# A wait for the previous slot's landings ahead of every second slot of gathers

## The chip, the core and the metric

The kernel runs on one core of a Trainium2 chip. The core has five engines that run their own instruction streams and meet at semaphores: TensorE (PE in the profile; its weight loads stand apart as PEld), VectorE (DVE), ScalarE (ACT), GpSimd (POOL) and SyncE (SP). 16 DMA engines move data between the chip's main memory (DRAM tensors here) and the core's own memory. The metric is the time on the device in microseconds (us). Before the change the median of three runs is 2221.47 us (2216.68 to 2223.11).

## The reference, cut to what matters

It is one layer of a graph network: 12,500 nodes with 128 numbers each, 200,000 edges sorted by their destination node.

```python
h = relu(layernorm(x))                                  # per node
l1 = linear(h) * node_attr                              # per node: 32 scalars and 32 vectors of 3
w = mlp(bessel(edge_weight) * cutoff(edge_weight))      # per edge: 4 x 32 weights, from 3 small layers
g = l1[src]                                             # per edge: the row of its source node
msg = products of w, g and edge_attr_4                  # per edge: 256 numbers
agg = segment_sum(msg, dst) / max(count, 1)             # per node
l2 = agg @ lin2 * node_attr / 8
alpha = tanh(agg[:, :64] @ alpha_w * node_attr / 8)
out = x + linear(h; sc) * node_attr + alpha * l2        # per node
```

`g = l1[src]` is the gather that this change is about.

## The kernel before, in words

A first stage (about 70 us) computes `l1` for all nodes and writes it to a DRAM table, `lin_table`, of 512 bytes per row. The main stage then goes over the edges. An iteration takes 3072 edges in four **slots** u = 0 to 3 of 768 edges, and a slot is six tiles of 128 edges, one edge per partition. There are 65 whole iterations (0 to 64) and a rest of half a slot (iteration 65). Iterations 1 to 24 also compute the `sc` part of the output (`share` in the code), 25 to 41 do the edges alone, and 42 to 63 also finish those nodes whose sums are complete (`early`). These three kinds are called stages A, B and C here. A last stage finishes the other nodes.

**Gathers.** GpSimd does nothing but the gathers in the main stage. One gather (L967) is one indirect DMA: 128 rows of `lin_table`, picked by 128 indices, into one tile of `lin_g`. A slot needs six of them. `lin_g` has room for four slots, and slot u has its own semaphore `gathered[u]`, which each landed gather raises by 16. In the comments below a slot is counted through all iterations as n = 4i + u. Before a slot's first gather GpSimd waits for `near_ready` (L955): slot n-4, which used the same room, has been summed. Before the third gather it waits for `h2_done` (L962), the second of the three small layers of slot n-1, and before the fifth for `sums_ready` (L965), the second summation of slot n-4. At u = 0 it first waits for the indices (`src_in`, L954). A wait is carried by the instruction that follows it in the program: a `nop`, or a register operation that works out the next wait's value.

**What uses a slot.** The engines work in program order, each with its own lead. In step u of iteration i (slot n):
- TensorE does layer 1 of slot n+3, layer 2 of n+2 (L1005), layer 3 of n+1 (L1015), then the second summation of n-1 (L1037) and the first summation of n (L1027);
- ScalarE does the two activations between the layers (L1136, L1142), then waits for all six landings of slot n+2 and scales the rows (L1154, six instructions), then copies the first sums of n out of PSUM (L1161);
- VectorE adds the second sums of n-2 to the running total `agg` (L1457, two instructions), forms the messages of slot n+1 (`late`, L1398 to L1406), waits for the landings of slot n+2 and multiplies those rows (`products`, L1368, then `columns`, L1376 to L1386). At u = 0 it ends with the basis of the next iteration (L1348, L1352), which layer 1 needs.

So the rows of slot n are first touched two steps before its messages are summed, and the order inside each engine is fixed. SyncE loads indices, distances and the like three iterations at a time ahead. The main loops of GpSimd, ScalarE and VectorE hold three iterations per turn.

Of the kernel before, what the change touches and what calls it, by code (L numbers as in the profile page):

```python
# [46 lines left out]
SLOTS = 4  # L47
# [59 lines left out]
def turn_of(i):  # L107
    return Turn(i, i % RING, i // RING)


def turn_in(t, first, k):

    start = turn_of(first)
    return Turn(RING * t + first, start.phase, t + start.full).ahead(k)
# [8 lines left out]
def gnn_kernel(nc, x, src, dst, sh, dist, node_vec, sc_ws, sc_wv, lin1_ws, lin1_wv,  # L123
# [44 lines left out]
    with ExitStack() as top:  # L168
# [35 lines left out]
        with ExitStack() as st:  # L204
# [3 lines left out]
            def sem(name):  # L208
                return st.enter_context(nc.semaphore(name))
# [424 lines left out]
        with ExitStack() as st:  # L634
# [82 lines left out]
            gathered = [sem(f"gathered{u}") for u in range(SLOTS)]  # L717
# [20 lines left out]
            def held(i):  # L738

                return slice(0, TILES, HALVES) if isinstance(i, int) and i == ITERS else slice(0, TILES)  # L740

            def landed(s, u):

                if isinstance(s.i, int) and s.i == ITERS:
                    return 16 * (TILES * ITERS + PAIRS)
                return 16 * (TILES * RING * s.full + TILES * (s.phase + 1))
# [5 lines left out]
            def slot_tiles(s, u):  # L752

                return lin_g[:, u * TILES:(u + 1) * TILES]
# [5 lines left out]
            def src_loads(s):  # L760

                return 16 * (s.full + (1 if s.phase else 0))
# [54 lines left out]
            with nc.Fori(0, passes):  # L817
                nc.sync.sem_clear(range(sems[0].num, sems[0].num + len(sems)))
                nc.all_engine_barrier()
                with nc.Block() as block:  # L820
# [128 lines left out]
                    @block.gpsimd  # L949
                    def _(pool):  # L950
                        def gather(s, u, first=False):
                            if not first:
                                if u == 0:
                                    pool.wait_ge(src_in[s.phase], src_loads(s))  # L954
                                pool.wait_ge(near_ready, s.i * SLOTS + u - SLOTS + 1)  # L955
                                pool.nop(nofuse=True)
                            rows = slice(0, LAST_ROWS if isinstance(s.i, int) and s.i == ITERS else P)
                            tiles = range(TILES)[held(s.i)]
                            for k, t in enumerate(tiles):
                                if not first and k == 2:  # L960
                                    pool.wait_ge(h2_done, s.i * SLOTS + u)
                                    pool.nop(nofuse=True)  # L962
                                if not first and k == 4:
                                    pool.wait_ge(sums_ready, s.i * SLOTS + u - SLOTS + 1)
                                    pool.nop(nofuse=True)  # L965
                                col = t % HALVES * PAIRS + t // HALVES
                                pool.indirect_dma_start(  # L967
                                    slot_tiles(s, u)[rows, t, :], None, lin_table,
                                    bass.IndirectOffsetOnAxis(ap=src_ix[rows, s.phase, u, col:col + 1], axis=0)).then_inc(gathered[u], 16)

                        for b in range(OB):
                            pool.wait_ge(lin_stored[b], 16 * (len(range(b, STEPS, OB)) + (REST if b == STEPS % OB else 0)))
                        for u in range(SLOTS):
                            gather(turn_of(0), u, first=True)
                        with pool.Fori(0, (ITERS - 2) // RING) as t:
                            for k in range(RING):
                                for u in range(SLOTS):
                                    gather(turn_in(t, 1, k), u)
                        for u in range(SLOTS):
                            gather(turn_of(ITERS - 1), u)  # L980
                        gather(turn_of(ITERS), 0)

                        for u in range(SLOTS):
                            pool.wait_ge(gathered[u], landed(turn_of(ITERS if u == 0 else ITERS - 1), u))
                        pool.dma_reset()
# [682 lines left out]
```

## Time and profile before

| | us |
|---|---|
| median of three runs | 2221.47 (2216.68 to 2223.11) |
| the profiled execution | 2219.37 |
| its span, first to last instruction | 2217.6 |
| busy: PE / DVE / ACT / POOL | 1715.2 / 1762.8 / 1055.3 / 1524.2 |

The profiled execution takes 1.8 us more than its span, and 2.1 us less than the median of the runs. No engine is busy for more than 79% of the span. A busy time counts the instructions themselves. Idle time before an instruction is shown with what ended it: another engine's instruction, a DMA's landing, or "issue" where the engine waited for nothing that the profile shows. For a gather, the instruction's end is not its landing: the instruction ends on GpSimd, and the rows arrive later, which shows only in those who wait for them.

### The profile page before, as it was taken

What the parts mean: (1) busy time and instruction counts of PE and PEld (TensorE: products, weight loads), DVE (VectorE), ACT (ScalarE), POOL (GpSimd) and SP (SyncE); (2) the same over time, 40 slices, a digit from 0 to 9 for tenths busy, and PEclk for the clock granted to TensorE, in tenths of its full rate; (3) what the DMA queues carried; (4) which work ended last, traced back from release to release, by engine and by line L of the source; (5) the groups of instructions that cost most, each with busy time, mean ns of one, the idle gap of its engine ahead of it and who ended that gap; (6) DMA issues with size and microseconds to landing.
All of it is one profiled execution on the core that took longest, in us unless ns stands there. A gap on an engine that the chain in (4) does not pass through costs nothing. (4 is left out here: it accounts for less than half of the span.)

```text
span 2217.6 us, 33478 instructions
## 1 busy us (share of the span) xinstructions
PE 1715.2 (77%) x7969; PEld 1139.5 (51%) x7969; DVE 1762.8 (79%) x4669; ACT 1055.3 (48%) x3049; POOL 1524.2 (69%) x1624
## 2 busy tenths in 40 slices
PE   6578878887878787878776877788687686777777
PEld 5455555555555555545444544455454454545455
DVE  8687788788877878778778777888787787878787
ACT  6454545454555555444444444454454444544443
POOL 7676677676776767677777767776676666766663
PEclk9798888888888889788888888899898898989999
DMA  7433233233323333222222222323323323233232
GB/s 221 94 74 74 60 75 75 71 67 74 75 68 67 77 74 69 54 57 56 56 54 57 57 53 55 69 57 71 70 62 70 72 61 69 67 64 76 58 74 56
DMA packets 347698, 155.72 MB, mean 70 GB/s; under 512 B 237983, under 2 KB 322048, under 8 KB 347584
## 3 DMA queue, kind: packets, MB, share of 16 engines
q0 software_dynamic: 50016, 102.51, 17.7%
q1 hardware_dynamic: 296938, 51.75, 13.2%
q14 instruction: 85, 0.70, 0.1%
q8 instruction: 29, 0.48, 0.1%
q10 hardware_dynamic: 630, 0.29, 0.0%
HBM read 134.27 MB, written 20.15 MB: 70 GB/s over the span
## 5 line engine op out<-in xcount | busy, mean ns | idle before, releaser
L967 POOL DMA_INDIRECT lin_g<-lin_table,src_ix x1563 | 1475.8, 944 | 648.6 <-issue 392.9
L1154 ACT ACTIVATE lin_sh<-lin_g,harm 128x128 f32<-128x128 f32 x1563 | 483.8, 389 | 275.9 <-DMA lin_g<-lin_table,src_ix 275.7
L1037 PE MATMUL ps_sums<-near_sums,far_hot 128*128 128x257 f32 x520 | 200.7, 473 | 350.7 <-DVE agg L1457 350.4
L1027 PE MATMUL ps_near<-msg,onehot 128*64 128x257 f32 x3126 | 468.7, 442 | 0.0
L1015 PE MATMUL ps_w<-w,h 128*128 128x256 f32 x1566 | 449.9, 431 | 0.5 <-DVE msg L1403 0.5
L1015 PEld LDWEIGHTS ps_w<-w,h 128*128 128x128 f32 x1566 | 392.1, 269 | 93.1 <-issue 28.3
L1398 DVE TENSOR_TENSOR msg<-lin_sh,ps_w 128x576 f32<-128x576 f32 (+1 forms) x261 | 195.2, 748 | 246.2 <-PE ps_w L1015 239.7
L996 PE MATMUL ps_h<-rbf,w 32*128 32x192 f32 x1044 | 258.9, 370 | 124.5 <-DVE rbf L1352 123.9
L1027 PEld LDWEIGHTS ps_near<-msg,onehot 128*64 128x64 f32 x3126 | 227.7, 154 | 210.0 <-issue 149.7
L1161 ACT ACTIVATE near_sums<-ps_near 128x257 f32<-128x257 f32 x261 | 100.6, 385 | 488.2 <-PE ps_near L1027 488.0
L1037 PEld LDWEIGHTS ps_sums<-near_sums,far_hot 128*128 128x128 f32 x520 | 106.1, 232 | 409.6 <-issue 398.9
L996 PEld LDWEIGHTS ps_h<-rbf,w 32*128 32x128 f32 x1044 | 175.8, 198 | 207.6 <-issue 170.6
L1005 PE MATMUL ps_h<-h,w 128*128 128x384 f32 x522 | 270.9, 604 | 0.0
L1457 DVE SCALAR_TENSOR_TENSOR agg<-ps_sums,at_lo,agg 128x257 f32 x260 | 124.9, 481 | 157.7 <-issue 156.7
L1136 ACT ACTIVATE h<-ps_h 128x384 f32<-128x384 f32 x261 | 127.7, 489 | 189.2 <-PE ps_h L996 189.1
L1386 DVE TENSOR_REDUCE dot<-lin_sh 128x192 f32<-128x576 f32 (+1 forms) x261 | 209.8, 804 | 0.0
L1368 DVE TENSOR_TENSOR lin_sh<-lin_g,ps_meta 128x576 f32<-128x576 f32 (+1 forms) x261 | 196.5, 753 | 0.8
L1406 DVE TENSOR_TENSOR msg<-w_s,ps_meta 128x576 f32<-128x576 f32 (+1 forms) x261 | 194.3, 745 | 0.0
L1142 ACT ACTIVATE h<-ps_h 128x384 f32<-128x384 f32 x261 | 128.1, 491 | 105.6 <-PE ps_h L1005 100.8
L1383 DVE TENSOR_TENSOR onehot<-iota,ps_meta 128x384 f32<-128x384 f32 (+1 forms) x261 | 142.1, 545 | 0.0
L1457 DVE SCALAR_TENSOR_TENSOR agg<-ps_sums,at_hi,agg 128x257 f32 x260 | 123.4, 475 | 0.0
L1005 PEld LDWEIGHTS ps_h<-h,w 128*128 128x128 f32 x522 | 84.9, 204 | 65.0 <-issue 65.0
(174 smaller groups left out, 1556.3 us busy)
## 6 DMA issues: line engine op xcount, KB each, us to landing
lin_g<-lin_table,src_ix POOLq DMA_INDIRECT x1563
dist_in<-in_edge_weight SPq DMA_DIRECT2D x67, 96.0 KB, 4.0
lin_table<-lin_out SPq DMA_DIRECT2D x24, 256.0 KB, 2.4
x_in<-in_x SPq DMA_DIRECT2D x24, 256.0 KB
skip_table<-x_in SPq DMA_DIRECT2D x24, 256.0 KB
xq<-in_x SPq DMA_DIRECT2D x23, 256.0 KB, 4.0
harm<-in_edge_attr SPq DMA_DIRECT2D x66, 48.0 KB
x_in<-skip_table SPq DMA_DIRECT2D x8, 256.0 KB
```

The source lines that it names most:

```text
L967: pool.indirect_dma_start(slot_tiles(s, u)[rows, t, :], None, lin_table, bass.IndirectOffsetOnAxis(ap=src_ix[rows, s.phase, u, col:col + 1 ...
L996: mm = pe.matmul(ps_h1[:, part * SEG:(part + 1) * SEG], w1[rows, 2 * k + part, :], rbf[rows, :], start=True, stop=True)
L1005: pe.matmul(ps_h2[:, 0:UNIT], w2[:], h1[:, k % 2, :], start=True, stop=True).then_inc(h2_done, 1)
L1015: mm = pe.matmul(ps_w[:, 2 * j * P:(2 * j + 2) * P], cols[:, j, :], w3[:], start=True, stop=True)
L1027: mm = pe.matmul(ps_near[half * NEAR:(half + 1) * NEAR, 0:MSG + 1], onehot[:, u, t, :], msg[:, u % 2, t, :], start=(j == 0), stop=(j == PA ...
L1037: pe.matmul(ps_nodes(i), far_hot[:, u, :], near_sums[:, u % 2, :], start=True, stop=True).then_inc(sums_ready, 1)
L1154: last = act.activation(lin_sh0[:, u % 2, j, :], slot_tiles(s, u)[:, j, :], ACT.Copy, scale=harm[:, s.phase, u, harm_col(j):harm_col(j) + 1])
L1368: dve.tensor_tensor(lin_sh[:, h], lin_v(s, u)[:, h], sh_vec(u)[:, h], ALU.mult).then_inc(lin_sh_ready, 1)
L1386: dve.tensor_reduce(dot[:, h], lin_sh[:, h].rearrange("p t m c -> p t c m"), AX_X, ALU.add).then_inc(dot_ready, 1)
L1398: dve.tensor_tensor(o10[:, h], scaled[:, h, MUL:].rearrange("p t (m c) -> p t m c", m=3), spread_m(w_part(2))[:, h], ALU.mult)
L1406: dve.tensor_tensor(o01[:, h], spread_m(w_s[:])[:, h], sh_vec(u)[:, h], ALU.mult).then_inc(msg_ready, 1)
L1457: dve.scalar_tensor_tensor(out=rows, in0=ps_nodes(i), scalar=part[:, bass.ds(g, 1)], in1=rows, op0=ALU.mult, op1=ALU.add).then_inc(added, 1)
```

## The change

At slots u = 0 and u = 2 of every iteration from 1 on, GpSimd waits for all six landings of the slot before (u = 3 of the iteration before, or u = 1 of the same one) before it goes on to the waits and gathers of this slot. Nothing else is changed; the three waits that were there stay. `landed` gives the value that `gathered[u]` has when a slot is complete.

```diff
                         def gather(s, u, first=False):
                             if not first:
+                                if u % 2 == 0:
+                                    before = s.ahead(-1) if u == 0 else s
+                                    pool.wait_ge(gathered[(u - 1) % SLOTS], landed(before, (u - 1) % SLOTS))
                                 if u == 0:
                                     pool.wait_ge(src_in[s.phase], src_loads(s))
                                 pool.wait_ge(near_ready, s.i * SLOTS + u - SLOTS + 1)
```

## Rows read from the trace of the kernel before

**Rows 1.** Page, part 5: costliest groups; busy us, mean ns, idle before, releaser.
```profile
L967 POOL DMA_INDIRECT lin_g<-lin_table,src_ix x1563 | 1475.8, 944 | 648.6 <-issue 392.9
```
**Rows 2.** Timeline of POOL: start us, us, instruction, idle before it and releaser.
```profile
1162.63 0.94 POOL L967 DMA_INDIRECT lin_g<-lin_table,src_ix  x1 [0.30 <-issue]
...
1182.65 0.94 POOL L967 DMA_INDIRECT lin_g<-lin_table,src_ix  x1 [0.30 <-issue]
1186.31 0.94 POOL L967 DMA_INDIRECT lin_g<-lin_table,src_ix  x1 [2.73 <-PE ps_sums L1037]
```
**Rows 3.** Busy time of L967 in stages A, B, C; clock, DMA share, GB/s.
```profile
100.46:870.55 770.09, 543.41 (x577) 0.85 0.32 71
870.55:1408.37 537.82, 385.19 (x408) 0.83 0.26 57
1408.37:2149.92 741.55, 498.36 (x528) 0.90 0.30 67
```
**Rows 4.** Waits of the whole span: who for whom, us, times, longest.
```profile
ACT near_sums L1161 <- PE ps_near L1027: 488.0, 247, 11.6
ACT lin_sh L1154 <- DMA lin_g<-lin_table,src_ix: 275.7, 149, 4.1
DVE msg L1398 <- PE ps_w L1015: 239.7, 106, 5.9
DVE agg L1457 <- issue: 156.7, 151, 7.8
```
**Rows 5.** Timeline: last gathers of slots 1 and 2 (iteration 46), ACT's first use.
```profile
1549.64 0.94 POOL L967 DMA_INDIRECT lin_g<-lin_table,src_ix  x1 [0.30 <-issue]
1552.15 1.86 ACT L1154 ACTIVATE lin_sh<-lin_g,harm 128x128 f32<-128x128 f32 x6 [0.90 <-DMA lin_g<-lin_table,src_ix]
...
1557.12 0.95 POOL L967 DMA_INDIRECT lin_g<-lin_table,src_ix  x1 [0.30 <-issue]
...
1559.73 1.86 ACT L1154 ACTIVATE lin_sh<-lin_g,harm 128x128 f32<-128x128 f32 x6 [1.89 <-DMA lin_g<-lin_table,src_ix]
```
**Rows 6.** Timeline: ACT and POOL, both released by `h2_done`, at two places.
```profile
1505.18 0.49 ACT L1142 ACTIVATE h<-ps_h 128x384 f32<-128x384 f32 x1 [0.35 <-PE ps_h L1005]
1505.90 0.94 POOL L967 DMA_INDIRECT lin_g<-lin_table,src_ix  x1 [0.82 <-PE ps_h L1005]
...
1576.14 0.49 ACT L1142 ACTIVATE h<-ps_h 128x384 f32<-128x384 f32 x1 [0.35 <-PE ps_h L1005]
1576.85 0.94 POOL L967 DMA_INDIRECT lin_g<-lin_table,src_ix  x1 [0.77 <-PE ps_h L1005]
```
**Rows 7.** Timeline: VectorE's first use of slot 2 (iteration 44).
```profile
1500.47 0.75 DVE L1368 TENSOR_TENSOR lin_sh<-lin_g,ps_meta 128x576 f32<-128x576 f32 x1
```
**Rows 8.** Timeline: VectorE's use of slot 1 (iteration 45), fifth gather of slot 3.
```profile
1522.25 0.76 DVE L1368 TENSOR_TENSOR lin_sh<-lin_g,ps_meta 128x576 f32<-128x576 f32 x1
...
1531.92 0.94 POOL L967 DMA_INDIRECT lin_g<-lin_table,src_ix  x1 [1.35 <-PE ps_sums L1037]
```
**Rows 9.** Timeline: the same in iteration 46, and the last one like it.
```profile
1555.03 0.76 DVE L1368 TENSOR_TENSOR lin_sh<-lin_g,ps_meta 128x576 f32<-128x576 f32 x1
...
1568.15 0.48 DVE L1457 SCALAR_TENSOR_TENSOR agg<-ps_sums,at_lo,agg 128x257 f32 x1 [7.56 <-issue]
...
1571.12 0.94 POOL L967 DMA_INDIRECT lin_g<-lin_table,src_ix  x1 [8.06 <-PE ps_sums L1037]
...
2083.02 0.94 POOL L967 DMA_INDIRECT lin_g<-lin_table,src_ix  x1 [6.99 <-PE ps_sums L1037]
```

## The prediction

> **What bounds the kernel now.** I read the groups of instructions first, then busy time by stage, then who waits for whom, then the timeline around single gathers. The chain that ended last only covers the closing stage, in which nothing changes.
>
> GpSimd runs 1563 gathers of 944 ns [rows 1]. In the timeline the next one starts 0.30 us after the last: 16 gathers in 1182.65 - 1162.63 = 20.02 us, so 1.25 us each [rows 2]. An iteration of 24 gathers therefore needs 30.0 us of GpSimd, though its busy time shows 22.7. By stage [rows 3]: A has 24 iterations in 770.09 us, 32.09 each; B 17 in 537.82, 31.64 each; C 22 in 741.55, 33.71 each. GpSimd's idle time beyond 0.305 us per gather is 770.09 - 543.41 - 577 x 0.305 = 50.7 us in A, 2.1 per iteration; 28.2 us in B, 1.7; 82.1 us in C, 3.7. So GpSimd is within 5 to 12% of being the bound, which its 69% of busy time hides.
>
> It is not quite the bound yet. VectorE's two large waits are for TensorE and "issue"; of the engines only ScalarE waits for the gathers' landings, 275.7 us [rows 4]. That wait has a cover behind it: ScalarE then waits 488.0 us for TensorE's first sums [rows 4]. VectorE uses slot 1 of iteration 46 at 1555.03 [rows 9], 2.9 us after it landed at 1552.15 [rows 5]. The compute loop sets the time and the gathers run a few us ahead of it.
>
> **The change part by part.** It adds one wait at u = 0 and one at u = 2 of iterations 1 to 64 and one in iteration 65: 129. It removes no instruction and moves none.
>
> *Price of one wait.* Landing: the last gather of slot 1 ends at 1549.64 + 0.94 = 1550.58 and ScalarE, waiting for it, starts at 1552.15: 1.57 us later; for slot 2 it is 1559.73 - 1558.07 = 1.66 [rows 5]. I take 1.62. Restart: one semaphore, `h2_done`, releases both ScalarE and GpSimd; ScalarE starts at 1505.18, the gather at 1505.90, and again 1576.14 and 1576.85 [rows 6]. GpSimd so starts 0.71 to 0.72 us after a release. The gap ahead of the slot's first gather becomes 1.62 + 0.71 = 2.33 us in place of 0.30: 2.03 more. The other waits of that slot now follow behind the new one and are long met, but the register operation and second check, and landings later than these two, add a little that no row prices on its own: from nothing to 0.5 us (the nearest row is the 0.3 us between two gathers, doubled at most). I take 2.1, near the lower end, because the two landings agree within 0.1. Behind the waiting instruction in GpSimd's stream are only gathers; those who wait for them are ScalarE and VectorE. SyncE's loads are not behind it.
>
> The Trainium skill's page "DMA: Bandwidth & Descriptors" ("Anatomy of one DMA") gives a DMA from GpSimd a fixed 2.0 us, mostly completion. Counted from the instruction's end for 64 KB, an estimate by that page is 2.15 us where the rows show 1.62; the sum below would rise by about 60 us.
>
> *What is absorbed.* 2 x 2.1 = 4.2 us per iteration go into the 2.1, 1.7 and 3.7 us of slack; the rest stays. An iteration bound by GpSimd takes 30.0 + 4.2 = 34.2 us, if its old waits find their condition met. Third gather of slot 0: VectorE's use of slot 2 at 1500.47 [rows 7] leads to the release of that gather at 1505.90 [rows 6], 5.4 us. In the new order GpSimd gets from the landing of slot 2 to that gather only after slot 3 (7.8 - 1.6 us), its landing and restart (2.3) and two gathers (2.5): 11.0. Met. Fifth gather of slot 3: from the use of slot 1 at 1522.25 to 1531.92 [rows 8] is 9.7 us; the new order has 0.7 + 10 x 1.25 = 13.2. Met, but for one iteration in three of stage C: there VectorE stands 7.56 us at "issue" and the same path is 1571.12 - 1555.03 = 16.1 us [rows 9]. There 16.1 - 13.2 = 2.9 us of waiting stay. The timeline has six such iterations (46, 49 to 61), the last with 6.99 us [rows 9].
>
> *Sum, with GpSimd as bound.*
> - A: 24 x (34.2 - 32.09) = 50.6 us
> - B: 17 x (34.2 - 31.64) = 43.5 us
> - C: 22 x 34.2 + 6 x 2.9 - 741.55 = 28.3 us
>
> Together 122 us. Iterations 64 and 65 add three waits, some 6 us, of which the lead at the end gives most back (the last products start some us after their landing); I count 0. Profiled execution: 2219.4 + 122 = 2341. The runs' median was 2.1 us above the profile, within their spread of 6.4; I say 2342.
>
> The ends: if the restart costs no more than a usual gap, the price is 1.62, an iteration 33.2, and the sum 27.6 + 27.2 + 9 = about 64 us, 2283. If it is 2.55, an iteration takes 35.1 and the sum is 72 + 59 + 45 = 176 us, 2395. No wait can gain by itself: it issues nothing and frees nothing earlier.
>
> *What is late next.* The lead of 2.9 us on VectorE is used up within an iteration or two; from then on VectorE itself waits for landings, and its work of some 32 us fits into 34 with 2 us to spare.
>
> **The rivals.**
>
> *The cover soaks it up (not slower).* The place is the third gather of slot 0 and the fifth of slot 3, where GpSimd already waits; the new wait would only move that time forward. It decides at a price of 2.1/2 = 1.05 us per wait in A, 0.83 in B and 1.85 in C: below these the iteration keeps its time, and the result is 2219 to 2224. For it: VectorE, which is never held by a landing now, has 2.9 us of lead. Against it: the lead is spent once and the price every iteration, and the landing alone is 1.57 us. 6%.
>
> *The restart is hidden.* If the next gather is prepared while the wait lasts, the gap is 1.62 + 0.05, the price 1.37 and an iteration 32.7: A 15, B 18, C about 0; 2253. The gathers' regular 0.30 us speaks for preparation ahead; against it, each release in rows 6 shows 0.71. 10%. By the Trainium skill, "Advanced Engine Details and Errata" ("Sequencer Loop"), an engine's instruction is read and queued while it waits for its semaphore, which would be this rival; the trace disagrees with 0.71 us.
>
> *The old waits stay too.* If late landings delay TensorE and so `h2_done` and `sums_ready`, nothing is absorbed: 129 x 2.1 = 271 us, 2490; half of it again on top of my sum, 2342 + 75 = 2417, is the milder form. For it: all these waits hang on slots that now land later, and TensorE's clock (granted 0.83 to 0.90 [rows 3]) may fall with more idle time. Against it: 11.0 and 13.2 us are there for paths of 5.4 and 9.7. 20%.
>
> *The wait is always met and does nothing.* The landing would have to come before the next gather, 0.30 us after the last one ended; rows 5 show 1.57. 2%.
>
> **How the numbers follow.** My forecast, GpSimd as the bound at 33.9 to 34.7 us per iteration, holds 62%: 2320 to 2375, with 2342 as its middle. The measurement tells 0.3% (6.7 us) from no change. Slower by over 0.3%: 62 + 10 + 20 = 92%. Within: most of the first and last rival, 6%. Faster: 2%. The range leaves out the first and last rival, half of the hidden restart and the upper part of the old waits: 2285 to 2415.
>
> **What would show it.** Right: GpSimd's idle time ahead of first gathers of slots 0 and 2 about 2.3 us, ended by a DMA landing, 129 times; waits for `ps_h` and `ps_sums` nearly gone, but for the six in stage C; iterations near 34.2 us in A and B alike; VectorE waiting for landings. Wrong: a gap of 1.3 or 2.9 us; or the old waits still there beside the new ones; or iterations at 32 us with the lead intact.

## The result, and the profile after

The changed kernel takes 2369.59 us (median of 8 runs, 2368.36 to 2370.48), the kernel before 2217.52 in the same comparison (8 runs). The ratio is 1.068 (95% interval 1.0669 to 1.0692): 152 us slower. The profiled execution has a span of 2367.2 us, 149.6 more than before. The prediction was 122 us, 2342 in a range of 2285 to 2415.

The page of the changed kernel, part 5 (L970 is the gather, L1371 VectorE's first use of a slot), answers to [rows 1]:

```profile
L970 POOL DMA_INDIRECT lin_g<-lin_table,src_ix x1563 | 1476.5, 945 | 803.3 <-issue 415.2
L1371 DVE TENSOR_TENSOR lin_sh<-lin_g,ps_meta 128x576 f32<-128x576 f32 (+1 forms) x261 | 196.5, 753 | 145.9 <-DMA lin_g<-lin_table,src_ix 145.2
```

The gathers take as long as before, 945 ns each; only the idle time ahead of them has grown, from 648.6 to 803.3 us. That is 154.7 us, slightly more than the 149.6 by which the span grew. VectorE, which was never held by a landing, now waits 145.2 us for them.

The busy time of the gathers in the three stages of the changed kernel (stretch, us, busy and count, clock, DMA share, GB/s), against [rows 3]:

```profile
101.25:948.31 847.06, 543.67 (x576) 0.82 0.29 64
948.31:1529.50 581.19, 385.11 (x408) 0.82 0.24 52
1529.50:2302.92 773.42, 498.95 (x528) 0.89 0.29 65
```

An iteration takes 847.06 / 24 = 35.29 us in A (32.09 before), 34.19 in B (31.64) and 35.16 in C (33.71). The three stages lose 77.0, 43.4 and 31.9 us.

The waits of the changed kernel, against [rows 4]:

```profile
ACT lin_sh L1157 <- DMA lin_g<-lin_table,src_ix: 920.8, 241, 7.2
...
POOL lin_g L970 <- DMA lin_g<-lin_table,src_ix: 277.8, 110, 3.9
DVE msg L1401 <- PE ps_w L1018: 247.7, 99, 6.4
...
DVE lin_sh L1371 <- DMA lin_g<-lin_table,src_ix: 145.2, 102, 2.5
ACT near_sums L1164 <- PE ps_near L1030: 138.6, 88, 7.0
```

ScalarE's cover (the wait for TensorE that stood behind its wait for the rows) is spent: its wait for TensorE's first sums fell from 488.0 to 138.6 us, its wait for landings rose from 275.7 to 920.8. All 129 first gathers behind a new wait now come 2.29 us or more after the gather ahead of them, 2.62 in the mean; the profile names the landing for 110 of them and `ps_near` for 19 (why, is said below). One step of the timeline shows the new order. Slot 1 of an iteration in stage B, last gather, and then the three that wait for its landing:

```profile
1269.85 0.95 POOL L970 DMA_INDIRECT lin_g<-lin_table,src_ix  x1 [0.30 <-issue]
...
1272.49 1.86 ACT L1157 ACTIVATE lin_sh<-lin_g,harm 128x128 f32<-128x128 f32 x6 [4.73 <-DMA lin_g<-lin_table,src_ix]
1272.58 0.75 DVE L1371 TENSOR_TENSOR lin_sh<-lin_g,ps_meta 128x576 f32<-128x576 f32 x1 [1.95 <-DMA lin_g<-lin_table,src_ix]
...
1273.28 0.95 POOL L970 DMA_INDIRECT lin_g<-lin_table,src_ix  x1 [2.48 <-DMA lin_g<-lin_table,src_ix]
```

The gather ends at 1270.80, ScalarE starts 1.69 us later, and GpSimd 0.79 us after ScalarE. The gap is 2.48 us in place of 0.30: a price of 2.18 in this place. Over stage B the iteration of 34.19 us less 24 x 1.25 = 30.0 leaves 2.1 us per wait.

### The profile page after: what moved, and what is told of

It is laid out like the page before. It is cut to its first block and busy times, and to the rows that moved or that the text cites. A ratio compares the mean times of both kernels' runs of the same rounds, so it can differ in the third digit from the quotient of the medians.

```text
span 2367.2 us, 33606 instructions
## 1 busy us (share of the span) xinstructions
PE 1743.2 (74%) x7969; PEld 1153.2 (49%) x7969; DVE 1764.8 (75%) x4669; ACT 1020.4 (43%) x3049; POOL 1525.6 (64%) x1624
## 5 line engine op out<-in xcount | busy, mean ns | idle before, releaser
L970 POOL DMA_INDIRECT lin_g<-lin_table,src_ix x1563 | 1476.5, 945 | 803.3 <-issue 415.2
L1157 ACT ACTIVATE lin_sh<-lin_g,harm 128x128 f32<-128x128 f32 x1563 | 484.8, 389 | 921.4 <-DMA lin_g<-lin_table,src_ix 920.8
L1030 PE MATMUL ps_near<-msg,onehot 128*64 128x257 f32 x3126 | 485.3, 454 | 0.0
L1018 PE MATMUL ps_w<-w,h 128*128 128x256 f32 x1566 | 436.6, 421 | 0.0
L1018 PEld LDWEIGHTS ps_w<-w,h 128*128 128x128 f32 x1566 | 388.6, 267 | 92.6 <-issue 31.9
L999 PE MATMUL ps_h<-rbf,w 32*128 32x192 f32 x1044 | 278.8, 393 | 180.0 <-DVE rbf L1355 179.4
L1030 PEld LDWEIGHTS ps_near<-msg,onehot 128*64 128x64 f32 x3126 | 233.5, 158 | 214.7 <-issue 157.8
L1040 PEld LDWEIGHTS ps_sums<-near_sums,far_hot 128*128 128x128 f32 x520 | 99.8, 220 | 475.5 <-issue 464.7
L999 PEld LDWEIGHTS ps_h<-rbf,w 32*128 32x128 f32 x1044 | 190.9, 214 | 267.0 <-issue 228.2
L1371 DVE TENSOR_TENSOR lin_sh<-lin_g,ps_meta 128x576 f32<-128x576 f32 (+1 forms) x261 | 196.5, 753 | 145.9 <-DMA lin_g<-lin_table,src_ix 145.2
L1008 PE MATMUL ps_h<-h,w 128*128 128x384 f32 x522 | 277.1, 617 | 0.0
L1164 ACT ACTIVATE near_sums<-ps_near 128x257 f32<-128x257 f32 x261 | 96.7, 371 | 138.6 <-PE ps_near L1030 138.6
```

Of the source, the lines that this page charges most:

```text
L970: pool.indirect_dma_start(slot_tiles(s, u)[rows, t, :], None, lin_table, bass.IndirectOffsetOnAxis(ap=src_ix[rows, s.phase, u, col:col + 1 ...
L999: mm = pe.matmul(ps_h1[:, part * SEG:(part + 1) * SEG], w1[rows, 2 * k + part, :], rbf[rows, :], start=True, stop=True)
L1008: pe.matmul(ps_h2[:, 0:UNIT], w2[:], h1[:, k % 2, :], start=True, stop=True).then_inc(h2_done, 1)
L1018: mm = pe.matmul(ps_w[:, 2 * j * P:(2 * j + 2) * P], cols[:, j, :], w3[:], start=True, stop=True)
L1030: mm = pe.matmul(ps_near[half * NEAR:(half + 1) * NEAR, 0:MSG + 1], onehot[:, u, t, :], msg[:, u % 2, t, :], start=(j == 0), stop=(j == PA ...
L1040: pe.matmul(ps_nodes(i), far_hot[:, u, :], near_sums[:, u % 2, :], start=True, stop=True).then_inc(sums_ready, 1)
```

## The experiments

Theory G is the prediction's: GpSimd becomes the bound; an iteration takes its 30 us of gathers plus the price of each unmet wait, as far as that is above what the iteration took before. Its rivals are named in the expectations.

**The waits alone, on landings that came long before.**

```diff
-pool.wait_ge(gathered[(u - 1) % SLOTS], landed(before, (u - 1) % SLOTS))
+pool.wait_ge(gathered[(u - 2) % SLOTS], landed(before, (u - 2) % SLOTS))
```

> The same 129 waits, but each on the landings of the slot two back, which came some 9 us earlier. Theory G (GpSimd is the bound, and only an unmet wait costs, 2.1 us each): nothing changes, 2217 to 2224 us, gaps ahead of first gathers 0.30 us. Rival I (a wait instruction or its register operations in GpSimd's stream cost by themselves): a good part of the 152 us, over 2260.

Measured: 2219.35 us, ratio 0.9998 (0.9987 to 1.0009). The instructions cost nothing that can be measured. The waits of GpSimd in this kernel are those of before (`ps_sums` 127.8 and `ps_h` 103.4 us there):

```profile
POOL lin_g L970 <- PE ps_sums L1040: 130.0, 113, 7.9
POOL lin_g L970 <- PE ps_h L1008: 100.9, 151, 4.7
```

**One wait per iteration.**

```diff
-if u % 2 == 0:
+if u == 0:        # and, in a second kernel, u == 2
```

> Only the wait at u = 0. Theory G: an iteration needs 30.0 + 2.15 = 32.1 us of GpSimd, about what stages A (32.1) and C (33.7) take anyway and 0.5 above B (31.6): 10 to 30 us slower, 2228 to 2248. Rival S (each wait adds its price whatever the others do): half of 152, 2294.

> Only the wait at u = 2. Theory G: 32.1 us per iteration in B and C and, with the 3.0 us that this wait took in stage A, 33.0 there: 7 us in B, some 22 in A, none in C: about 2245 (2228 to 2255). Rival S: 2294.

Measured: 2243.29 us with u = 0 alone (ratio 1.0109, 1.0089 to 1.013) and 2262.3 with u = 2 alone (1.0193, 1.0171 to 1.0214). Half of 152 would be 2294: both lie well below it, and their excesses, 24 and 43 us, make 67 together, less than half of what the pair costs. The slack of an iteration can be spent once. The first lies where theory G put it (2228 to 2248). The second misses its upper end by 7 us. The stages of the kernel with u = 2 alone:

```profile
99.31:897.33 798.02, 543.59 (x577) 0.85 0.30 68
897.33:1451.82 554.49, 385.09 (x408) 0.82 0.26 55
1451.82:2195.89 744.07, 499.17 (x529) 0.90 0.30 67
```

Stage A takes 33.25 us per iteration (33.0 expected) and B 32.62 (32.1 expected). In B the timeline shows why: the new wait makes a gap of 2.48 us in the mean, 2.2 above the regular one, and the old waits are not gone: slot 0's third and fifth gather still wait 0.61 and 0.46 us, together 0.45 above the regular gap. 30.0 + 2.2 + 0.45 is the 32.6. Near the point where GpSimd and the compute loop need the same time, each waits for the other now and then, and theory G's sum leaves that out.

**All four waits.**

```diff
-if u % 2 == 0:
+if True:
```

> The wait at all four slots. Theory G: 30.0 + 4 x 2.13 = 38.5 us per iteration, some 39.4 in A; A +175, B +117, C +111: about 2620 (2590 to 2640), so the second pair of waits costs 250 us where the first cost 152, as no slack is left to absorb it. Rival S: another 152, 2522.

Measured: 2605.86 us (ratio 1.1741, 1.1711 to 1.1772). The stages:

```profile
102.23:1029.24 927.01, 544.42 (x576) 0.79 0.26 59
1029.24:1683.88 654.64, 385.52 (x408) 0.77 0.22 47
1683.88:2537.25 853.37, 499.19 (x528) 0.85 0.26 59
```

38.63, 38.51 and 38.79 us per iteration: all stages nearly equal, as GpSimd's own sum of 30.0 + 4 x 2.13 = 38.5 says, whatever else a stage does. The 39.4 expected in A did not come: slot 1, whose landing is late there in the changed kernel (below), is on time here. The second pair of waits costs 236 us where the first cost 152. A fixed price for each (2522) is ruled out.

**Less work on GpSimd: five gathers in place of six.** From iteration 1 on, the sixth tile of each slot keeps old rows.

```diff
-tiles = range(TILES)[held(s.i)]
+tiles = range(TILES if first or held(s.i).step else 5)[held(s.i)]
```

`landed` counts five per iteration to match. The cut was made in the changed kernel and in the one before.

> The changed kernel with five gathers per slot in place of six from iteration 1 on (the sixth tile keeps old rows). Theory G: an iteration needs 25.0 + 4.3 = 29.3 us of GpSimd, below the 31.6 to 33.7 us of the compute loop, so the waits are absorbed: 2190 to 2230, within 15 us of the same cut without the waits. Rival S: 130 to 152 us above it.

> The kernel before with five gathers per slot in place of six. Theory G (before the change the compute loop set the time, the gathers ran ahead of it): 2195 to 2218, at most 1% faster. Rival P (GpSimd was the bound before too): a sixth of its 30 us per iteration less, down to 1900 to 2100.

Measured: 2218.96 us with the waits (ratio to the kernel before 1.0004, 0.9992 to 1.0015) and 2218.1 without (0.9996, 0.9985 to 1.0007). The gathers in the first and in the second:

```profile
L970 POOL DMA_INDIRECT lin_g<-lin_table,src_ix x1307 | 1234.1, 944 | 884.8 <-DMA lin_g<-lin_table,src_ix 330.6
```
```profile
L967 POOL DMA_INDIRECT lin_g<-lin_table,src_ix x1307 | 1234.4, 944 | 891.1 <-issue 336.1
```

With the waits GpSimd stands 330.6 us at landings, more than the 277.8 of the changed kernel, and it costs nothing. That is the cause: the waits matter only because 24 gathers and their price don't fit into the iteration. And the kernel before does not gain from a sixth less work on GpSimd (2218.1 us, at the upper end of theory G's 2195 to 2218), so GpSimd was not its bound, though its 30.0 us fill 89 to 95% of the iteration.

**The same waits, later in the slot.** The wait is carried by a `nop` of its own.

```diff
-if u % 2 == 0:
+if not first and u % 2 == 0 and k == 1:     # in a second kernel, k == 2
```

> The changed kernel's waits at u = 0 and 2, placed ahead of the slot's second gather in place of its first. Theory G: one gather (1.25 us) runs while the landing is awaited, the price falls from 2.1 to 0.8 us, an iteration needs 31.6 us, less than or equal to what all stages took before, but for some late landings in A: 2217 to 2234. Rival D (a wait for a landing costs the full restart of GpSimd wherever it stands): over 2300.

> The waits at u = 0 and 2 ahead of the slot's third gather. Theory G: two gathers (2.5 us) run while the landing is awaited, more than the 2.33 us of landing and restart; the wait is nearly always met: 2217 to 2226. Rival D: over 2300.

Measured: 2233.67 us ahead of the second gather (ratio 1.0067, 1.0041 to 1.0094; five runs from 2225.78 to 2236.92, the median at the upper end of the forecast) and 2219.54 ahead of the third (1.0003, 0.999 to 1.0016). GpSimd in the first of the two, stage B, a slot's first gather and the one with the wait:

```profile
1057.49 0.94 POOL L971 DMA_INDIRECT lin_g<-lin_table,src_ix  x1 [0.30 <-issue]
1059.48 0.94 POOL L971 DMA_INDIRECT lin_g<-lin_table,src_ix  x1 [1.05 <-DMA lin_g<-lin_table,src_ix]
```

The gap is 1.05 us in place of 0.30, a price of 0.75 where 0.8 was expected, under the 0.83 us at which stage B's slack ends. The stages of this kernel:

```profile
99.46:883.62 784.16, 543.95 (x576) 0.85 0.29 69
883.62:1422.73 539.11, 385.21 (x408) 0.84 0.25 57
1422.73:2165.55 742.82, 499.48 (x529) 0.90 0.29 67
```

B and C stay within 1.3 us of before; the 14 us of the profiled execution are all in stage A (784.16 against 770.09), where the gap ahead of slot 2's second gather is 2.12 us in the mean, as slot 1 lands late there too. Behind two gathers, landing and restart cost nothing that can be measured here. The prediction's rival of the cover is right below its price and wrong above it.

**Stage A's excess.** The sum missed by 26 us there. The timeline of the changed kernel in stage A shows SyncE's load of x and its loads for later iterations (the distances three ahead, the others two) around the last gather of slot 1 (434.79):

```profile
433.46 0.38 SPq L848 DMA_DIRECT2D x_in<-in_x  x1
...
434.78 0.58 SPq L841 DMA_DIRECT2D dist_in<-in_edge_weight  x1
434.79 0.94 POOL L970 DMA_INDIRECT lin_g<-lin_table,src_ix  x1 [0.30 <-issue]
435.55 0.44 SPq L827 DMA_DIRECT2D harm<-in_edge_attr  x1
...
438.56 1.86 ACT L1157 ACTIVATE lin_sh<-lin_g,harm 128x128 f32<-128x128 f32 x6 [5.74 <-DMA lin_g<-lin_table,src_ix]
439.35 0.94 POOL L970 DMA_INDIRECT lin_g<-lin_table,src_ix  x1 [3.62 <-PE ps_near L1030]
```

`x_in` is the 256 KB load of x. The indices (434.15), the distances, `harm` and two more (436.09 and 436.81) are called the small loads here. The gather ends at 435.73 and ScalarE, which waits for its landing, starts 2.83 us later, not 1.6. Over stage A this time is 2.62 us in the median (1.97 to 3.15), in stage B 1.58. GpSimd follows 0.79 us behind ScalarE as in stage B (0.78 to 0.80 in all 63 iterations), so its wait was for the landing too; the profile names `ps_near`, of which one ended in between, but the sum that GpSimd needs is that of four slots back. Three kernels test what delays the landing: the waits at odd slots, a small load of x (with one full load ahead of the first iteration), and x behind the other loads.

```diff
-if u % 2 == 0:
+if u % 2 == 1:
```
```diff
-sp.dma_start(x_in[:], node_rows(x, n))
+sp.dma_start(x_in[:, 0:1, 0:8], node_rows(x, n)[:, 0:1, 0:8])
```
```diff
-if share and not isinstance(s.i, int):
-    sp.wait_ge(rows_stored, REST_X + 16 * (s.i - 1))
-    load_step(s.i - 1)
...
 load_near(s.ahead(2))
+if share and not isinstance(s.i, int):
+    sp.wait_ge(rows_stored, REST_X + 16 * (s.i - 1))
+    load_step(s.i - 1)
```

> The waits at u = 1 and u = 3 in place of 0 and 2, so for the landings of slots 0 and 2, away from SyncE's loads at the end of slot 1 in stage A. Theory X (in stage A the landing of slot 1 is late because of those loads, and that is the 26 us by which the sum missed): all stages near 34.2 us per iteration, 2341 (2332 to 2350). Rival Y (stage A's iterations are longer for another reason, such as the extra work of that stage): 2365 to 2372 as with even slots.

> The changed kernel with the 256 KB load of x in stage A cut to 4 KB (the sc part of the output is computed from old rows). Theory X1 (that load delays the gathers' landing): the gap ahead of slot 2 in stage A falls from 3.3 to 2.4 us, 2347 (2340 to 2353). Rival X2 (the burst of small loads behind it does): 2363 to 2371.

> The changed kernel with the 256 KB load of x, and the wait for the store ahead of it, moved behind the other loads of the iteration. X1: the load of x still falls on the end of slot 1, 2363 to 2374. X2: the burst of small loads starts some 2.5 us earlier and is over before the last gathers of slot 1, 2347 (2340 to 2353).

Measured: odd slots 2351.59 us (ratio 1.0612, 1.0591 to 1.0634); the small load of x 2348.07 (1.0597, 1.0575 to 1.0619); x behind the other loads 2341.39 (1.0565, 1.0543 to 1.0587). Stage A in the first and the third:

```profile
99.42:920.57 821.15, 543.52 (x576) 0.86 0.28 66
```
```profile
101.63:924.29 822.66, 543.80 (x576) 0.81 0.28 66
```

Both give 34.2 to 34.3 us per iteration, the 34.2 of the prediction, with all of stage A's own work in place: rival Y falls. The odd kernel misses its upper end by 1.6 us through another stage: its stage C takes 778.48 us where the changed kernel takes 773.42, with landings of slot 2, for which it waits, coming 1.9 to 3.1 us after the last gather. SyncE issues a store of 256 KB 0.4 to 1.3 us ahead of that gather's end; that the store is the cause is not tested.

Between x and the small loads neither rival holds alone: the small load of x gives the time that X1 forecast, x behind the others the time that X2 forecast. In the third kernel x is loaded at nearly the same place as in the changed one, 2.2 us ahead of the end of slot 1's last gather (median of stage A; 425.52 and 427.63 below) in place of 2.5, and the small loads 3.6 us earlier than there; the landing is on time (1.58 us):

```profile
425.52 0.37 SPq L848 DMA_DIRECT2D x_in<-in_x  x1
...
426.69 0.94 POOL L970 DMA_INDIRECT lin_g<-lin_table,src_ix  x1 [0.30 <-issue]
...
430.03 0.94 POOL L970 DMA_INDIRECT lin_g<-lin_table,src_ix  x1 [2.39 <-DMA lin_g<-lin_table,src_ix]
```

So x alone delays nothing there. With the small loads alone (second kernel) stage A takes 828.72 us, 18.3 less than the changed kernel but 6 more than the third: slot 1 lands 1.89 us after its last gather, 0.3 later. The full delay needs the small loads issued behind x while the last gather lands. The kernels with odd waits and with all four agree: there the same loads, x first, are all issued 3.7 us or more ahead of the gather's end (medians), and the landing takes 1.59 us. A store of 256 KB stands ahead of the loads in all these kernels; its part is not tested, and how the DMA engines share that time the runs don't show.

## Why the prediction held, and where it missed

- *What bounds the kernel before*: right. A sixth less work on GpSimd gains nothing (2218.1 us), and a price below the slack costs nothing in B and C.
- *Price of a wait*, 2.1 us: right in stage B, 2.1, by landing (1.69) and restart (0.79) as read from [rows 5, 6]. The prediction's estimate by the Trainium skill, "DMA: Bandwidth & Descriptors" ("Anatomy of one DMA"), 2.15 us if counted from the gather's end, is above the 1.69 of this place and below the 2.83 of stage A. The rival by which the restart is hidden falls: GpSimd starts 0.79 us behind ScalarE after the same landing. The Trainium skill, "Advanced Engine Details and Errata" ("Sequencer Loop"), has an engine's instruction read and queued while it waits for its semaphore; the 0.79 us are there all the same.
- *Stage B*: 43.5 us predicted, 43.4 measured.
- *Stage C*: 28.3 predicted, 31.9 measured. The gaps at the two new waits are 2.48 and 2.46 us in the mean of stage C, where the sum has 2.40 (2.1 and the regular 0.3); that is 3 us in 22 iterations. The six long waits stay nearly as worked out, 2.8 to 3.3 us beyond the regular gap for 2.9; the fifth gather of slot 3 in iteration 46 now waits 3.09 us where it waited 8.06 [rows 9]:

```profile
1698.63 0.94 POOL L970 DMA_INDIRECT lin_g<-lin_table,src_ix  x1 [3.09 <-PE ps_sums L1040]
```

- *Stage A*: 50.6 predicted, 77.0 measured. This is the term that was mis-sized. The price of the wait at u = 2 was taken from two landings in stage C, and there is no such price for all stages: in A the landing of slot 1 is later by about 1 us, in 23 iterations some 22 us, and the mean gap ahead of slot 2 is 3.35 us, beyond the 2.9 that the prediction named as a sign of being wrong. Moving the loads away gives back 847.06 - 822.66 = 24.4 us; some 2 of them are hardly due to the move, as stage B is shorter there as well (34.10 us per iteration for 34.19). Before the change SyncE issued x 0.5 us behind the end of slot 1's last gather and the small loads 1.0 to 3.7 us behind it (medians of stage A), and slot 1 landed after 1.65 us. The change brought them together, and one wait is enough: with u = 0 alone slot 1 lands after 2.75 us, which costs little there as GpSimd does not wait for it. The other 4 us are iteration 1, which the sum gave 34.2 us like the others and which takes 38.24. There the old waits stay beside the new ones: slot 0's third gather waits 2.46 us for `ps_h`, its fifth 1.23 for `ps_sums`:

```profile
101.25:139.49 38.24, 22.64 (x24) 0.77 0.25 56
139.49:948.31 808.82, 521.03 (x552) 0.82 0.29 65
```

- *Outside the stages*: counted as 0, measured -2.6 us (0.8 later at the start, and 3.4 given back at the end). The three stages together lose 152.2 us; less 2.6 that is 149.6, the growth of the span.
- *What is late next*: right. VectorE waits for landings, 145.2 us.
- *The old waits nearly gone*: right; `ps_sums` fell from 127.8 to 36.4 us and `ps_h` from 103.4 to 8.9. That rival falls but for iteration 1.
- *Iterations alike in A and B*: wrong, 35.3 and 34.2. A is also outside the 33.9 to 34.7 us per iteration of the forecast; the measured 2369.59 us lies inside its 2320 to 2375 because B came out as worked out and C nearly so.

## What to carry to other kernels

An engine that issues transfers back to back can be near its bound without its busy time saying so: count its instructions times the distance between their starts, here 30.0 of 32 us at 69% busy. A wait for one's own transfers, right behind the last issue, then cost landing plus restart each time in this kernel, as far as no slack took it up, and nothing two issues later. And a price read in one stage holds for that stage: look what other transfers will be in flight at the moment at which the last issue will then land.

## What was not expected of the hardware

- After the same release GpSimd starts 0.7 to 0.8 us later than ScalarE, so a full stop of the gathers costs more than the landing itself shows.
- A gather of 64 KB that lands 1.6 us after its instruction's end (told by ScalarE's start) lands 2.6 us after it, in the median of stage A, when a 256 KB load and the small loads behind it are issued from 2.5 us ahead of that end to 0.7 us behind it; the same 256 KB with the small loads 3.6 us earlier delays nothing, and the small loads alone 0.3 us.
- TensorE's granted clock was 0.87 in the span of the kernel before, 0.85 in the changed one and 0.81 with all four waits; the time of the last is nevertheless within 0.3 us per iteration of the sum on GpSimd in every stage.
